# Moving three pieces of VectorE work between the steps of a fused pre-norm block: statistics of x, normalisation of its second tile, and a feed-forward result

### What does this kernel compute?

```python
def reference(x, ...):
    # attention on the normalised x
    n = layernorm(x)
    q, k, v = split(n @ qkv_w + qkv_b, 3)            # 16 heads of 32
    local = window_attention(q, k, v)                # each token: the 128 before it
    pooled = n.reshape(B, 64, S // 64, D).mean(2)    # 64 chunks
    rq, (rk, rv) = n @ rq_w + rq_b, split(pooled @ rkv_w + rkv_b, 2)   # 4 heads of 32
    remote = latent_attention(rq, rk, rv) @ rout_w + rout_b            # earlier chunks only
    gate = sigmoid(local @ gl_w + remote @ gr_w)     # per head
    mixed = gate * local + (1 - gate) * remote
    x = x + mixed @ out_w + out_b
    # feed-forward on the normalised sum
    n = layernorm(x)
    return x + n @ int4_rounded(kernel) + bias + (n @ a) @ b
```

### What does the change do?

Statistics of the x two groups on (`stats_x`) go from step 3 to the end of step 2's work. The normalisation and the cast of that x (`norm_of_x`) are called for each tile by itself: the first tile's stay in step 5, the second's go to step 6. The second feed-forward result (`finish(g, 1)`) goes from step 7, behind that step's maxima, to the end of step 6. All of it is VectorE's program; the other engines' programs are as before.

```diff
--- before.py
+++ after.py
@@ -376,14 +376,14 @@
             after(pool, ve1, g + 1)
             pool.tensor_tensor(rstd[:, 0], vareps[:, 0], eps_t[:], ALU.pow).then_inc(rstd1, 1)
 
-        def norm_of_x(dve, g):
+        def norm_of_x(dve, g, tiles):
             after(dve, rstd1, g + 1)
-            for j in range(GT_TILES):
+            for j in tiles:
                 dve.tensor_scalar(xin[:, j, :], xin[:, j, :], meanvar[:, 0, j, 0:1], rstd[:, 0, j:j + 1],
                                   ALU.subtract, ALU.mult).then_inc(xn1, 1)
 
             after(dve, pool_mm, g)
-            for j in range(GT_TILES):
+            for j in tiles:
                 after(dve, x_turned[j], 16 * (g - X_BY_PE))
                 after(dve, xn1, GT_TILES * g + j + 1)
                 dve.tensor_copy(xs[:, j, 0, :], xin[:, j, :]).then_inc(xhi, 1)
@@ -1446,7 +1446,7 @@
             stats_of_x(dve, 0)
             for k in range(KC):
                 if k == 1:
-                    norm_of_x(dve, 0)
+                    norm_of_x(dve, 0, range(GT_TILES))
                 dve.wait_ge(qk_in[k], 16)
                 last = row_max(col(qk_max, k), w_qk[:, k])
             dve.wait_ge(qkvb_in, 16)
@@ -1630,9 +1630,9 @@
                 if is_group(g + 2):
                     stats_of_x(dve, g + 2)
 
-            def norm_x(g):
+            def norm_x(g, *tiles):
                 if is_group(g + 2):
-                    norm_of_x(dve, g + 2)
+                    norm_of_x(dve, g + 2, tiles)
 
             def finish(g, j):
 
@@ -1647,12 +1647,12 @@
 
                 work = [lambda: (stats_y(g - 2, 1), norm_y(g, 0), pooled_parts(g), values(g, 0)),
                         lambda: (latent_v_turned(g), latent_mask(g), norm_y(g, 1)),
-                        lambda: (qk_high(g, 0), latent_kv(g)),
-                        lambda: (qk_high(g, 1), stats_x(g)),
+                        lambda: (qk_high(g, 0), latent_kv(g), stats_x(g)),
+                        lambda: qk_high(g, 1),
                         lambda: (qk_high(g, 2), gated(g, 0), gated(g, 1), latent_invert(g)),
-                        lambda: (qk_high(g, 3), values(g, 1), norm_x(g)),
-                        lambda: None,
-                        lambda: (latent_parts(g), finish(g, 1), residual(g, 0), stats_y(g - 1, 0), residual(g, 1))]
+                        lambda: (qk_high(g, 3), values(g, 1), norm_x(g, 0)),
+                        lambda: norm_x(g, 1),
+                        lambda: (latent_parts(g), residual(g, 0), stats_y(g - 1, 0), residual(g, 1))]
                 if g == -1:
                     low_half(dve, "qk", 0)
                     low_half(dve, "qk", 1)
@@ -1667,7 +1667,7 @@
                     take_tops(1)
                     second_scales()
                     qk_high(g, 3)
-                    norm_x(g)
+                    norm_x(g, 0, 1)
                     low_half(dve, "rkv"), low_half(dve, "rq"), low_half(dve, "v")
                     latent_kv(g)
                     third_maxima()
@@ -1690,6 +1690,8 @@
                         part(*prior)
                     if s == 3:
                         gate_parts(g, 0), gate_parts(g, 1)
+                    if s == 6:
+                        finish(g, 1)
                     for weights in prepared.get((g, s), ()):
                         weights()
```

### Where does the old version spend its time?

One profiled execution on the slowest core, in us unless ns is written; L12 is line 12 of the kernel. 1 busy time (PEld: TensorE's weight loads), 2 busy tenths in 40 slices (PEclk: granted clock), 3 DMA queues, 4 the chain that ended last, 5 costly groups with the idle time before them and its releaser, 6 DMA issues.

```text
span 449.6 us, 11633 instructions; the slowest of 8 cores (443.4 to 449.6 us)
## 1 busy us (share of the span) xinstructions
PE 399.8 (89%) x4234; PEld 274.5 (61%) x4234; DVE 370.4 (82%) x739; ACT 318.3 (71%) x992; POOL 289.3 (64%) x283
## 2 busy tenths in 40 slices
PE   0475989588989999999999999999999999799785
PEld 0363577357855886578657865786578655655432
DVE  5888659978797989898989888988897969979552
ACT  1544759988995698569856985698658975997411
POOL 4983104746775777578757875778566746846872
PEclk9997689888998999999999999999999999989799
DMA  7984301351025322762155124522343232000301
GB/s 201 288 224 121 95 2 45 85 118 39 25 66 105 115 56 63 137 125 48 48 138 146 43 54 120 156 43 63 96 118 48 72 95 72 1 2 2 93 26 70
DMA packets 45897, 38.95 MB, mean 87 GB/s; under 512 B 29888, under 2 KB 30912, under 8 KB 45840
## 3 DMA queue, kind: packets, MB, share of 16 engines
q1 hardware_dynamic: 43872, 38.03, 33.1%
q0 software_dynamic: 416, 0.17, 0.3%
q10 hardware_dynamic: 1552, 0.01, 0.2%
HBM read 15.64 MB, written 4.19 MB: 44 GB/s over the span
## 4 chain that ended last, share of the span: by engine, by line
PE 72%; ACT 14%; DVE 8%; issue 3%; DMA 2%; POOL 1%; SPq 0%; DVEq 0%; ACTq 0%
PE wide L548 46%; PE ps_loc L594 7%; PE ps_pt L579 6%; ACT prob L900 5%; PE ps_prev L562 4%; PE ps_own L570 2%; PE wide L751 2%; DMA stage<-L_attn_qkv_w 2%; ACT qk_f L928 1%; ACT prob L891 1%; DVE qk_max L1300 1%; PE wide L698 1%; PE wide L761 1%; DVE prob L1465 1%; PE wide L675 1%
## 5 line engine op out<-in xcount | busy, mean ns | idle before, releaser
L900 ACT ACTIVATE prob<-prob,ebias,scales 128x128 f32<-128x128 f32 x256 | 123.2, 482 | 2.1
L1224 POOL TENSOR_TENSOR prob<-prob,pinv 128x512 f32<-128x512 f32 x64 | 66.8, 1043 | 83.2 <-DVE pinv L1474 76.8
L548 PE MATMUL wide<-xT,wqk 128*128 128x256 f16 x768 | 95.2, 284 | 4.2 <-DVE wqk L403 4.1
L548 PEld LDWEIGHTS wide<-xT,wqk 128*128 128x128 f16 x768 | 77.6, 102 | 15.8 <-DVE wqk L403 4.1
L1481 DVE TENSOR_TENSOR prob_t<-ps_pt,sides_t 128x1024 f32<-128x1024 f32 x64 | 77.1, 1205 | 10.7 <-PE ps_pt L579 10.6
L891 ACT ACTIVATE prob<-ps_prev 128x512 f32<-128x512 f32 x60 | 35.4, 589 | 50.6 <-PE ps_prev L565 50.6
L1157 POOL TENSOR_TENSOR qk_s<-qk_f,qk_s 128x512 f16<-128x512 f32 x32 | 38.2, 1194 | 31.3 <-DVE qk_s L1557 31.3
L1465 DVE COPY_PREDICATED prob<-own_mask,ps_own 128x512 f32<-128x512 int32 x64 | 46.5, 726 | 7.7 <-ACT prob L891 4.6
L900 ACT ACTIVATION_READ_ACCUMULATOR prob<-prob,ebias,scales 128x1 f32 x256 | 47.8, 187 | 0.0
L548 PE MATMUL wide<-wffn,yT 128*128 128x512 f16 x192 | 47.7, 403 | 0.0
L1469 DVE TENSOR_REDUCE negm<-prob 128x4 f32<-128x512 f32 x64 | 43.9, 686 | 2.2
(11 more groups left out here) (239 smaller groups left out, 803.7 us busy)
## 6 DMA issues: line engine op xcount, KB each, us to landing
q_st<-qk_s SPq DMA_DIRECT2D x96, 64.0 KB, 2.0
k_st<-qk_s SPq DMA_DIRECT2D x96, 64.0 KB, 2.0
xin<-L_attn_x SPq DMA_DIRECT2D x8, 512.0 KB, 4.4
stage<-L_attn_x SPq DMA_DIRECT2D x8, 512.0 KB, 5.0
y<-stage SPq DMA_DIRECT2D x16, 256.0 KB, 2.2
stage<-L_attn_qkv_w SPq DMA_DIRECT2D x4, 512.0 KB, 9.2
vals<-L_attn_qkv_w SPq DMA_DIRECT2D x1, 1024.0 KB, 16.8
prob_t<-L_attn_rkv_w SPq DMA_DIRECT2D x1, 512.0 KB, 11.3
```

The costliest lines, as they stand in the source:

```text
L548: mm = pe.matmul(outp, lhs(a, k), rhs(b, k), start=(t == 0), stop=(t == len(terms) - 1))
L900: ins = act.activation(prob[:, slot(g, s), h, :], prob[:, slot(g, s), h, :], ACT.Exp, scale=s_exp, bias=ebias[:, s % 2, h:h + 1], accum_ou ...
L1224: pool.tensor_tensor(prob[:, slot(g, s)], prob[:, slot(g, s)], pinv[:, s % 2].unsqueeze(2).to_broadcast([P, HQ, P]), ALU.mult).then_inc(no ...
```

### What were the times without the change?

| what | before |
|---|---|
| median of 3 runs | 451.2 us (450.95 to 453.01) |
| profiled execution, its own time | 451.32 us |
| span of the profiled core, the slowest | 449.6 us (cores: 443.4 to 449.6) |
| TensorE (PE) busy | 399.8 us, 89% |
| VectorE (DVE) busy | 370.4 us, 82% |
| ScalarE (ACT) busy | 318.3 us, 71% |
| GpSimd (POOL) busy | 289.3 us, 64% |
| chain that ended last, by engine | PE 72%, ACT 14%, DVE 8%, issue 3%, DMA 2%, POOL 1% |

### Did it help?

New time over old: 0.9973, so close to no change.

The changed kernel takes 450.84 us, against 452.35 us for the kernel before in the same comparison (medians of 20 runs each). The ratio is 0.9973, with a 95% interval from 0.9963 to 0.9982: faster by 0.27%, about 1.2 us. Executions in which a die of the chip ran visibly slower than the other are in the medians but left out of all ratios; three of the experiments had too few others for a ratio and are read by their undisturbed cores alone.

What follows compares the result with a forecast made beforehand. The prediction took TensorE to bound the kernel from 170 us to 354 us. It took 1.0 us gained in the early groups and nothing elsewhere: 451.2 - 1.0 = 450.2 us, between 447.2 us and 453.2 us.

Steps and rivals of the forecast that it cites:

- the likeliest case (within 0.5%): Whole kernel: time within 0.5% of the kernel before, chance 0.59, beside 0.26 for faster and 0.15 for slower.
- TensorE is the limit from 170 us to 354 us: From 170 us to 354 us: TensorE busy all 46.00 us of one stretch at full clock, VectorE 40.97 us.
- the statistics put 1.2 us of work in front of step 2's reciprocal: Step 2: of 2.5 us statistics, 1.2 us is not hidden in VectorE's 1.26 us wait; step 3 gives it back.
- the way to be slower: Six groups still normalising an x: step 2's 1.2 us reaches TensorE through delayed maxima, 7.4 us, 458.6 us; slower had chance 0.15.
- the feed-forward result ahead of the last maxima reaches nobody: Steps 6 and 7: the 0.74 us result delays the last maxima by up to 0.7 us, expected inside TensorE's slack.
- half of the 2.0 us that TensorE idles between 125 us and 170 us is gained: Early groups, where VectorE also prepares weights: 1.0 us of TensorE's 2.0 us idle time taken as gained.
- the second tile costs half of a 2.13 us normalisation and a cast: Step 6: VectorE's 1.38 us wait for TensorE's transposes takes most of the second tile's half of the 2.13 us.
- nothing changes elsewhere, and nearly all shifts stay inside TensorE's slack: Outside the early groups: TensorE asks for these products only after projections in its own queue, so no gain there.

### Why was the prediction right on the time and wrong on part of the way there?

The main cause (each core works through 8 groups of 8 steps): in group 1 TensorE waited 1.26 us for probabilities in step 6, behind a first wait of 0.74 us, and on 5 of 8 cores its granted clock then fell from 2.4 to 1.2 GHz for a part of steps 6 and 7. The change cuts the second wait to 0.58 us, and the clock no longer falls there on any core. The wait ends with the probabilities, which GpSimd normalises by a reciprocal that VectorE computes behind the normalisation of x; before, both tiles of x stood ahead of it, and now one. Counted over the undisturbed cores of all runs, the clock fell there on 7 of 12 with both tiles in step 5 and on none of 34 with the second tile in step 6 and no other instruction ahead of the reciprocal. With one more 0.68 us instruction ahead of the reciprocal, which put the second wait back to 1.18 us, it fell on 6 of 8, and the gain was gone (ratio 1.0003 to the kernel before, where the change has 0.9973).

- The forecast was 1.0 us faster; 1.2 us were measured. The direction, the size and the likeliest case (within 0.5%) held. That the sizes lie so close is luck: the forecast took half of an idle time, and the runs showed a fall of the clock of 19.49 - 17.95 = 1.54 us that went away, less 0.31 us by which the steps concerned became longer otherwise.
- That TensorE is the limit from 170 us to 354 us, with nothing to be gained there: right. Groups 3 to 6 took 183.9 us on TensorE before and, within 0.1 us, after.
- That the statistics put 1.2 us of work in front of step 2's reciprocal, and that this stays in TensorE's slack: right. With the statistics and the feed-forward result moved and the normalisation left alone, groups 3 to 6 took 183.9 us as before, and the three steps in which the full change acted took 19.48 us on a core whose clock fell, against 19.49 us before. So the way to be slower, this 1.2 us in each of six groups (7.4 us, with the 1.23 us of the rows), did not come.
- That the feed-forward result ahead of the last maxima reaches nobody: right, by the 183.9 us of the same run.
- That half of the 2.0 us that TensorE idles between 125 us and 170 us is gained: the place was right, the term was wrong. The idle time went from 2.0 to 2.1 us: 0.68 us of it went in group 1's step 6, and 0.82 us came in group 2's step 1. The gain came out of the clock, 0.96 before and 1.00 after in that stretch, which stood in the rows that the forecast used and had no term in it. On a core whose clock had not fallen the three steps (6 and 7 of group 1, 1 of group 2) became longer, by 18.26 - 17.95 = 0.31 us. The time is that of the slowest core, and on that one the clock did fall.
- That the second tile costs half of a 2.13 us normalisation and a cast, and that most of it fits into the 1.38 us wait of step 6: mis-sized. In group 3 it did cut that wait to 0.23 us. But the two tiles took 2.7 us in a row before; in two pieces they take 2.06 us and 2.5 us in group 1, 1.8 us more. Moved out of the row, the casts meet GpSimd's instructions: a cast takes 0.81 to 1.17 us while GpSimd subtracts, 0.41 us before.
- That nothing changes elsewhere, and nearly all shifts stay inside TensorE's slack, was the step that failed. VectorE came late into group 2, and in its step 1 TensorE waited 0.82 us for the memory bank that VectorE's copies of the pooled parts free, 1.0 us by the length of the step. With the second tile cut to 2 columns that step became 0.4 us shorter, by as much as VectorE was earlier. With the copies taken ahead of VectorE's other work, TensorE no longer waited for the bank, but 0.95 us for its next probabilities.

The casts, by the source line in the trace, 100 to 360 us, on one core before and then after (shortest, median and longest, in ns):

```profile
L389 DVE CAST xs<-xin x10: 411/413/415, 132.3 to 315.3; 128x512 f16<-128x512 f32 x10
```

```profile
L389 DVE CAST xs<-xin x10: 806/1166/1171, 128.5 to 315.1; 128x512 f16<-128x512 f32 x10
```

A cast in step 5 of group 1 after, the GpSimd instruction beside it, and GpSimd's wait for the reciprocal before:

```profile
131.08 1.17 DVE L389 CAST xs<-xin 128x512 f16<-128x512 f32 x1
130.63 1.33 POOL L1157 TENSOR_TENSOR qk_s<-qk_f,qk_s 128x512 f16<-128x512 f32 x1
```

```profile
133.17 1.04 POOL L1224 TENSOR_TENSOR prob<-prob,pinv 128x512 f32<-128x512 f32 x1 [1.12 <-DVE pinv L1474]
```

On the slowest core after, all 20 of these normalisations and casts between 100 and 360 us end 0.3 us after an instruction of GpSimd ends, as here 132.25 us beside 131.96 us. Cut to 2 columns they end 0.02 to 0.03 us after one. The Trainium skill, "SBUF — State Buffer", section "Who interferes with whom", gives a reason: VectorE's copies, casts and tensor_scalar can use a second port pair that is GpSimd's too, and the one that issues second "fully blocks" until the other is through. The rows agree, down to 0.99 us for 128x2 elements. The two casts in a row before took 0.41 us each: there GpSimd sat idle for 1.12 us, waiting for the reciprocal behind them.

What stays open: why the clock falls on some cores and not on others at the same waits (1.25 to 1.26 us before, 1.17 to 1.18 us with the wait put back), and why the last group with the end differs by 3 to 4 us between cores of one execution. And no run took the fall away without the second tile's move.

### What carries over to other kernels?

Before a TensorE-bound kernel is called settled, look at the granted clock stretch by stretch and core by core: here 0.7 us more of waiting cost a further 1.5 us by the clock behind it, and on some cores only, the slowest among them. When work is moved into another engine's wait, its old duration holds only if its neighbours on GpSimd are the same there. A gain in one step is only kept if the engine that made it is not then late for the next group.

### What did the runs show of the hardware?

- A VectorE tensor_scalar of 128x2 elements took 0.99 us and a cast of 128x2 took 0.62 us, each ending within 0.03 us of a GpSimd instruction. Over the whole kernel, on the slowest cores, splitting the row of normalisations and casts into two pieces raised the casts from 6.0 to 13.7 us and lowered the normalisations from 14.9 to 12.1 us: 4.9 us of VectorE's 8.2 us more. The other two moves changed it too: the gate's low halves in step 3 (line 1575) went from 7.9 to 12.9 us, and with these two moves alone to 12.9 and 13.1 us on two undisturbed cores.
- Waits of 0.74 us and 1.26 us with a short burst of products between them were followed by a fall of the granted clock on some cores; with 0.73 us and 0.58 us no core showed one. A single wait of 1.79 us, in step 0 of group 1, was followed by one on 3 of 8 cores before and 4 of 8 after. On the slowest core of the kernel before the clock was granted at 0.66 from 134 us to 136 us and at 0.50, its lower level, from 136 us to 138 us. A fall behind the first two waits cost 0.6 to 0.8 us in step 6 and 0.8 to 0.9 us in step 7, 1.5 us together; one behind the 1.79 us cost 1.3 to 1.7 us in its step.
